# Row maxima and decays of a gated recurrence: spread over the partitions by DMA instead of by selector products

**Trace summary.** How to read it: one execution, slowest core, us unless ns; L and a number is a source line. 1 busy time by engine, 2 the same in 40 slices (tenths; PEclk the granted TensorE clock), 3 DMA queues, 4 the chain that set the end, 5 groups by cost and what they waited for, 6 DMA issues and landing times.

```text
span 1763.5 us, 39449 instructions
## 1 busy us (share of the span) xinstructions
PE 1686.4 (96%) x13560; PEld 1492.8 (85%) x13560; DVE 1384.1 (78%) x3123; ACT 722.0 (41%) x1761; POOL 1092.0 (62%) x1574
## 2 busy tenths in 40 slices
PE   7899999999999999999999999999999999999996
PEld 5788888888888888888888888888888888888885
DVE  4687878787878887877888887888887888787874
ACT  3444333444433444434444434444433444433341
POOL 7176565676565666565666565667566667656564
PEclk9999999999999999999999999999999999999997
DMA  7000000000000000000000000000000000000000
GB/s 224 7 10 13 9 6 12 12 9 12 9 6 12 12 9 12 9 6 12 12 9 12 9 7 11 12 9 12 12 9 6 12 12 9 12 9 6 13 7 7
DMA packets 26378, 26.73 MB, mean 15 GB/s; under 512 B 4320, under 2 KB 22624, under 8 KB 26352
## 3 DMA queue, kind: packets, MB, share of 16 engines
q1 hardware_dynamic: 23888, 26.39, 4.8%
q10 hardware_dynamic: 2464, 0.01, 0.1%
HBM read 18.00 MB, written 8.39 MB: 15 GB/s over the span
## 4 chain that ended last, share of the span: by engine, by line
POOL 37%; PE 34%; issue 18%; DVE 5%; POOLq 2%; ACT 0%; DVEq 0%; ACTq 0%
POOL mh_sc L1229 6%; POOL hid L1239 5%; PE ring L726 5%; POOL hid L1235 4%; PE ring L728 4%; PE ring L727 4%; PE ring L804 4%; PE num_ps L868 4%; PE ring L805 4%; PE ring L806 4%; POOL hid L1240 3%; POOL kact_lo L1179 3%; POOL kact L1173 2%; POOL sr L1199 2%; POOL base L1165 2%
## 5 line engine op out<-in xcount | busy, mean ns | idle before, releaser
L1108 ACT ACTIVATE dec<-sc_ps,cols_aw 128x128 f32<-128x128 f32 x512 | 139.0, 382 | 392.6 <-PE sc_ps L815 392.6
L1193 POOL TENSOR_SCALAR_AFFINE_SELECT dec<-dec 128x1024 f32<-128x1024 f32 x64 | 70.2, 1096 | 179.2 <-ACT dec L1108 169.2
L1199 POOL TENSOR_TENSOR sr<-sr,mhg_all 128x512 f32<-128x512 f32 x64 | 81.8, 1278 | 118.1 <-DVE sk L1451 118.1
L726 PE MATMUL ring<-xc_hi,wk_hi 128*128 128x256 f32 x512 | 148.0, 289 | 0.0
L727 PE MATMUL ring<-xc_lo,wk_hi 128*128 128x256 f32 x512 | 145.3, 284 | 0.0
L728 PE MATMUL ring<-xc_hi,wk_lo 128*128 128x256 f32 x512 | 145.1, 283 | 0.0
L728 PE MATMUL ring<-xc_hi,wq_lo 128*128 128x256 f32 x512 | 144.8, 283 | 0.0
L726 PE MATMUL ring<-xc_hi,wq_hi 128*128 128x256 f32 x512 | 144.8, 283 | 0.0
L727 PE MATMUL ring<-xc_lo,wq_hi 128*128 128x256 f32 x512 | 144.8, 283 | 0.0
L1447 DVE TENSOR_TENSOR sk<-ring,bs_all 128x512 f32<-128x512 f32 x64 | 44.3, 692 | 114.5 <-PE ring L806 114.5
L1185 POOL TENSOR_TENSOR base<-base,xa 128x512 f32<-128x512 f32 x32 | 41.0, 1282 | 144.2 <-DVE xa L1417 144.2
(11 more groups left out here) (263 smaller groups left out, 5930.4 us busy)
## 6 DMA issues: line engine op xcount, KB each, us to landing
xin<-in_L_attn_x_dram SPq DMA_DIRECT2D x32, 256.0 KB, 2.8
out_dram<-base SPq DMA_DIRECT2D x64, 128.0 KB, 1.7
stage<-in_L_attn_W_q_dram SPq DMA_DIRECT2D x1, 1024.0 KB, 7.4
stage<-in_L_attn_W_k_dram SPq DMA_DIRECT2D x1, 1024.0 KB, 10.3
stage<-in_L_attn_W_v_dram SPq DMA_DIRECT2D x1, 1024.0 KB, 6.6
stage<-in_L_attn_W_o_dram SPq DMA_DIRECT2D x1, 1024.0 KB, 8.8
stage<-in_L_attn_W_skip_dram SPq DMA_DIRECT2D x1, 1024.0 KB, 11.0
ul<-in_L_attn_W_up_l_dram SPq DMA_DIRECT2D x1, 512.0 KB, 4.9
```

The costliest lines, as they stand in the source:

```text
L726: pe.matmul(dst, w[0], act[0], start=first, stop=False, skip_group_check=True)
L1108: ins = nc.scalar.activation(dec[:, j, i, :], sc_ps[:, j, i * T:(i + 1) * T], ACT.Exp, scale=-1.0, bias=cols_aw[:, c, hd:hd + 1])
L1199: nc.gpsimd.tensor_tensor(sr[c][:], sr[c][:], mhg_all[:], ALU.mult).then_inc(gain_ready, 1)
```

**Timings so far.**

- runs: 1764.94 us median of 3, 1764.36 to 1765.54
- profiled execution: 1765.26 us, of which the span of the trace is 1763.5
- TensorE, products: busy 1686.4 us, 96% of the span
- VectorE: busy 1384.1 us, 78%
- POOL: busy 1092.0 us, 62%
- ScalarE: busy 722.0 us, 41%
- DMA: 26.73 MB in all; after the weights are loaded the queues are idle but for some 10 GB/s

**Computes.**

```python
def step(carry, inp):
    c, n, m = carry
    qt, kt, vt, it, ft = inp
    m_t = jnp.maximum(ft + m, it)
    ie = jnp.exp(it - m_t)
    fe = jnp.exp(ft - m_t + m)
    c = fe * c + ie * einsum('bhd,bhe->bhde', vt, kt)
    n = fe * n + ie * kt
    num = einsum('bhde,bhe->bhd', c, qt)
    den = jnp.maximum(jnp.sum(n * qt, -1, keepdims=True), 1.0)
    return ((c, n, m_t), num / den)
```

**Change tried.** SP writes row_M to a scratch in DRAM, waits until it is there, and reads it back with four DMAs that each repeat rows of it on all 128 partitions, straight into dec, which now has a buffer for each chunk. ScalarE's exponentials work in place on dec and wait for these DMAs. The same is done with row_g, into a new g_all, from which VectorE takes the decays. `maxima`, `decay`, `parts`, `sel` and the decay's place in the ring go. The wait of k_tokens in chunk 0 is new, and TensorE waits on q_dec directly. SP's loop is written out.

```diff
-            with nc.Fori(0, B - 1, engines=[sp.engine], hint_back_edge=True) as b:
+            spread_rows(True, 0)
+            for b in range(B - 1):
                 body(b, False)
...
+            def spread_rows(first, n):
+                sp.wait_ge(dve_front_step, ROW_STEPS * (n + 1))
+                if not first:
+                    for c in range(2):
+                        sp.wait_ge(m_spread[c], 32 * n)
+                sp.dma_start(rows_dram[0], row_M[:]).then_inc(m_saved, 16)
+                sp.wait_ge(m_saved, 16 * (n + 1))
+                for c in range(2):
+                    if not first:
+                        sp.wait_ge(num_filled, 2 * n + (c - 1))
+                    for j in range(2):
+                        rows = rows_dram[0][j:H:2, c * T:(c + 1) * T]
+                        sp.dma_start(dec[c][:, j], rows.partition_broadcast(T)).then_inc(m_spread[c], 16)
+                sp.wait_ge(exp_rows_ready, 2 * n + 2)
+                if not first:
+                    sp.wait_ge(g_spread, 32 * n)
+                sp.dma_start(rows_dram[1], row_g[:]).then_inc(g_saved, 16)
+                sp.wait_ge(g_saved, 16 * (n + 1))
+                if not first:
+                    sp.wait_ge(q_dec_ready, 2 * n)
+                for j in range(2):
+                    p = slice(HD * j, HD * (j + 1))
+                    sp.dma_start(g_all[p], rows_dram[1][j:H:2, :].partition_broadcast(HD)).then_inc(g_spread, 16)
...
                         sp.dma_start(out_dram[tile_of(b, h, c)], base[h][:, c, :]).then_inc(out_stored[c], 16)
+                        if c == 0 and not (last and h == 1):
+                            spread_rows(False, b * 2 + (h + 1))
...
                         tokens(kind, b, h, c, "r", xa_t[h], wr, KD)
-                        maxima(b, h, c, n)
                         tokens(kind, b, h, c, "skip", xc, ws, KP)
-                        decay(kind, b, h, c, n)
                         k_tokens(kind, b, h, c)
...
             def k_tokens(kind, b, h, c):
+                if c == 0:
+                    pe.wait_ge(decays_ready[0], tile_of(b, h, 0) + 1)
...
+                act.wait_ge(m_spread[c], 32 * (n + 1))
                 for j in range(2):
-                    act.wait_ge(sc_filled[j], sc_use(b, h, c, 1, j))
                     for i in range(4):
                         hd = 2 * i + j
-                        ins = nc.scalar.activation(dec[:, j, i, :], sc_ps[:, j, i * T:(i + 1) * T], ACT.Exp,
+                        ins = nc.scalar.activation(dec[c][:, j, i, :], dec[c][:, j, i, :], ACT.Exp,
                                                    scale=-1.0, bias=cols_aw[:, c, hd:hd + 1])
-                    ins.then_inc(sc_emptied[j], 1)
+                    ins.then_inc(decays_ready[j], 1)
...
-                bank, emptied = filled(kind, b, ("decay", h, c))
-                d = bank.rearrange("p (j t) -> p j t", j=PAIRS)
+                if c == 0:
+                    dve.wait_ge(g_spread, 32 * (b * 2 + (h + 1)))
+                d = g_all[:, :, c * T:(c + 1) * T]
                 nc.vector.tensor_copy(carry[:], d[:, :, T - 1])
-                nc.vector.tensor_tensor(q_dec[:], q_t[:, :, c * T:(c + 1) * T], d, ALU.mult).then_inc(emptied, 1)
+                nc.vector.tensor_tensor(q_dec[:], q_t[:, :, c * T:(c + 1) * T], d, ALU.mult).then_inc(q_dec_ready, 1)
...
                 gate_rows(kind, b, r, n, h, link)
-                parts(m_parts, row_M[:], link)
-                dve.wait_ge(exp_rows_ready, 2 * n + 2)
-                parts(g_parts, row_g[:], link)
```

More of the change, by code:

```diff
@@ L36, in ring_order @@
         front = kind == "body" or h == 0
-        out += [(p, h, 0) for p in ("r", "skip", "decay", "kt", "v")]
-        out += [(p, h, 1) for p in ("o", "r", "skip", "decay", "kt")]
+        out += [(p, h, 0) for p in ("r", "skip", "kt", "v")]
+        out += [(p, h, 1) for p in ("o", "r", "skip", "kt")]
         out += [(p, h + 1, 0) for p in ("xf", "xa")] if front else []
@@ L352, in _ @@
                 nc.gpsimd.memset(ident[:], 0.0).then_inc(const_ready, 1)
-                nc.gpsimd.memset(sel[:], 0.0).then_inc(const_ready, 1)
-                pool.wait_ge(const_ready, 2)
+                pool.wait_ge(const_ready, 1)
                 nc.gpsimd.affine_select(out=ident[:], in_=ident[:], compare_op=ALU.not_equal, fill=1.0, base=0,
                                         pattern=[[-1, T]], channel_multiplier=1).then_inc(const_ready, 1)
[L358 to L362, removed]
                 steps = [0]
@@ L583, in mlstm_rwkv_block @@
         th_r = k_w
-        dec = sb("dec", [T, 2, PAIRS, T])
+        dec = [sb(f"dec{c}", [T, 2, PAIRS, T]) for c in range(2)]
+        g_all = sb("g_all", [T, PAIRS, HALF])
+        rows_dram = nc.dram_tensor("row_scratch", [2, H, HALF], F32, kind="Internal").ap()
         v_sb = sb("v_sb", [T, H * HW])
@@ L628, in mlstm_rwkv_block @@
         exp_rows_ready = sem("exp_rows_ready")
-        parts_ready = sem("parts_ready")
+        m_saved = sem("m_saved")
+        g_saved = sem("g_saved")
+        m_spread = [sem(f"m_spread{c}") for c in range(2)]
+        g_spread = sem("g_spread")
+        decays_ready = [sem(f"decays_ready{j}") for j in range(2)]
+        q_dec_ready = sem("q_dec_ready")
         sc_filled = [sem(f"sc_filled{j}") for j in range(2)]
@@ L656, in mlstm_rwkv_block @@
         pool_tile_step = sem("pool_tile_step")
-        SC_TURNS = (3, 2)
-        SC_USES = (3 * 4 - 1, 2 * 4)
+        SC_TURNS = (2, 1)
+        SC_USES = (2 * 4 - 1, 4)
+        ROW_STEPS = 4
         def sc_use(b, h, c, k, j):
@@ L807, in tokens @@
                 mm.then_inc(filled, 1)
[L809 to L817, removed]
             def scores(b, h, c):
@@ L856, in numerators @@
                 pe.wait_ge(num_emptied, t + 1)
-                emptied(kind, b, ("decay", h, c))
+                pe.wait_ge(q_dec_ready, t + 1)
                 for j in range(PAIRS):
@@ L864, in numerators @@
                 for i in range(2):
-                    pe.wait_ge(sc_emptied[i], sc_free(b, h, c, 2, i))
+                    pe.wait_ge(sc_emptied[i], sc_free(b, h, c, 1, i))
                     for j in range(PAIRS):
                         hd = 2 * j + i
-                        mm = pe.matmul(num_ps[:, i, j * HW:(j + 1) * HW], dec[:, i, j, :],
+                        mm = pe.matmul(num_ps[:, i, j * HW:(j + 1) * HW], dec[c][:, i, j, :],
                                        v_sb[:, hd * HW:(hd + 1) * HW], start=False, stop=True, skip_group_check=True)
@@ L1189, in mask @@
                 for j in range(2):
-                    pool.wait_ge(sc_emptied[j], sc_free(b, h, c, 1, j))
+                    pool.wait_ge(decays_ready[j], tile_of(b, h, c) + 1)
                 settle(pool, pool_settled)
-                d = dec[:].rearrange("p j i t -> p (j i) t")
+                d = dec[c][:].rearrange("p j i t -> p (j i) t")
                 nc.gpsimd.affine_select(out=d, in_=d, compare_op=ALU.is_ge, fill=0.0, base=0,
@@ L1278, in _ @@
         def _(dve):
[L1280 removed]
+            FRONT_STEPS = ROW_STEPS
             def filled(kind, b, use):
@@ L1386, in gate_rows @@
                                                   initial=row_m[h][:, 0:1], op0=ALU.add, op1=ALU.max))
+                if kind != "first":
+                    dve.wait_ge(m_saved, 16 * n)
                 nc.vector.tensor_tensor(rows_aw[0:H, :], row_i[:], row_F[:], ALU.subtract)
@@ L1475, in weigh_scores @@
                 for j in range(2):
-                    dve.wait_ge(sc_filled[j], sc_use(b, h, c, 2, j))
-                    nc.vector.tensor_tensor(dec[:, j], sc_ps[:, j, :].rearrange("p (i t) -> p i t", i=PAIRS),
-                                            dec[:, j], ALU.mult).then_inc(sc_emptied[j], 1)
+                    dve.wait_ge(sc_filled[j], sc_use(b, h, c, 1, j))
+                    nc.vector.tensor_tensor(dec[c][:, j], sc_ps[:, j, :].rearrange("p (i t) -> p i t", i=PAIRS),
+                                            dec[c][:, j], ALU.mult).then_inc(sc_emptied[j], 1)
             def v_copy(kind, b, h, c):
```

23 lines of the change are left out of this document (5 added, 18 removed).

**Effect.** Change in run time: -1.8%.

The changed kernel takes 1733.43 us (median of 4 runs, 1733.02 to 1734.39); before took 1764.87 on the same chip. The ratio is 0.9822, 95% interval 0.9805 to 0.9839: 31.4 us less, where 28.5 were forecast. The profiled execution took 1734.39 with a span of 1732.6.

A forecast was written before the change was run, and what follows sets the result against it. A loop from TensorE's skip product of chunk 1 through VectorE and POOL back to ffn_v was taken as the bound. Maxima's 0.92 us x 31 halves, other terms 0, gave 28.5 us off, so 1736; range 1721 to 1840.

The forecast's parts named there:

- Maxima, 0.92 us a half: TensorE loses eight maxima products a chunk ahead of the skip product, 0.46 us in each of two chunks; all counted.
- Decay products, 0 (0.09 at most): TensorE loses four decay products a chunk, 0.24 us, behind the skip product; counted 0, at most 0.09 in chunk 0.
- VectorE's small instructions, 0: VectorE loses ten instructions cutting rows into bf16 parts, some 3.5 us a half, off the loop: counted 0.
- (a): ScalarE's exponentials read spread rows from SBUF instead of PSUM and, freed of a 2.67 us wait, end no later: 0.
- (b): TensorE's k_tokens of chunk 0 now waits for the first four exponentials; 0 if the first maxima land by about 822.
- (c): VectorE's decayed queries now have two SBUF operands; in chunk 1 they take silu's stall: 0 net, 0.5 us either way.
- rival 2: Chance 0.08: POOL and VectorE eat the gain, the second SBUF operand costing 0.89 us a half in chunk 1; 1764 us.
- (d): The DMAs on SP's queue, saves and spreads of maxima and decays, bring the decays on time with 1.2 us left.
- M + G: Moving times of the maxima's and the decays' spreads, taken as 4.8 and 1.6, 6.4 us; on time below about 7.6.
- Rival 1: Chance 0.37: decays arrive late behind the maxima's spreads in SP's queue, 2.4 to 4.4 us; 1811 to 1873 us.
- Rival 3: Chance 0.05: the saving only lengthens TensorE's wait for POOL's kact_lo, by 1.4 us; 1765 us.
- the sign that I gave for the forecast: TensorE waits only at kact_lo, near 1.6 us a half, and up to 0.2 at the dec operand.

The follow-up runs named there:

- the weighing-first run: The changed kernel, with VectorE in chunk 1 weighing the key tokens ahead of the carry copy and the decayed queries: 1732.74 us, ratio 0.9822.
- The two detour runs: The changed kernel with one or three more 8 KB saves, each waited for, ahead of the decay save: 1736.97 us (0.984) and 1935.45 us (1.0997).
- the fastest kernel: The changed kernel, with the carry copy and decayed queries of chunk 1 moved ahead of the skip on VectorE: 1716.98 us, ratio 0.9733.
- the run whose spreads nobody reads: The kernel with only the maxima by DMA, with decays also saved and spread into an unread buffer: 1718.81 us, ratio 0.9746.

**Why the prediction came out.**

The time (1736 forecast, 1733.43 measured) and the half (near 51.6, 51.57 measured) are right. The terms behind them are not all of the right size.

- **Maxima, 0.92 us a half: mis-sized.** Alone they bring 46 us, and from kact_lo to kact_lo a half takes 51.26 us where it took 52.62: 1.36 less. TensorE's 0.92 is in it. With the rest, 0.44, goes that an earlier skip takes silu out of the mask's way and, with that, POOL's product on hid out of silu's; what each of the two is worth there wasn't measured apart. I had seen silu's long case, but I priced its end only together with the new operand, and didn't look at what POOL loses.
- **Decay products, 0 (0.09 at most): right.** 0.1 a half in the run with a quarter of them. **VectorE's small instructions, 0: right**, 1.0001.
- **(a) and (b), 0: borne out.** No engine waits for the maxima's spreads, and k_tokens' wait isn't among TensorE's waits.
- **(c) The stall changes places, 0 net: right in sum, wrong in place.** I said that the decayed queries would take it. They took 0.68 throughout; the copy ahead of them was stalled, and that stall cost nothing, as the weighing-first run shows. What cost is POOL's hid: 1.47 us beside silu before, 1.54 beside the decayed queries after, 1.04 beside neither. So the prediction's 0 was a gain of about 0.5 a half from the maxima and a loss of 0.4 from the decays (1733.4 - 1720.2 = 13 us over 31). My loop had VectorE alone set the pace from the skip product to the gated skip; in chunk 1 of the changed kernel POOL's work from the mask to base sets it, as the runs with the weighing first and with the decayed queries early show. That the gain and the loss nearly cancel, and the time came within 3 us of the forecast, is luck. My rival 2 named the right pair of engines and the wrong victim; its price, 0.89, was VectorE's.
- **(d) On time, 1.2 us to spare: right.** M + G was smaller than taken: 30 ns a packet of 512 B, not 37, and the decays come some 2.1 us ahead of their use. The two detour runs bracket the margin: with one more round trip three carry copies wait, with three all 32.
- **Rival 1** didn't occur; its price was too low if anything. 2.7 us late, inside its 2.4 to 4.4, is (2.7 - 0.92) x 31 = 55 us by its sum, 1820, and the execution that shows it took 1913.73. The lower clock is no part of that sum. **Rival 3** didn't occur: the wait for kact_lo stayed at 1.4. But the sign that I gave for the forecast, 1.6 there, didn't show either: the 0.2 sits at v_sb, where it came to 0.46. It was not what set the time: in the run with the weighing first that wait is gone from all halves but one, other waits of TensorE are longer, and the time is the same. The 9.2 us for kact, which the sign didn't allow for either, stand in the fastest kernel too (9.0).

The Trainium skill, page "SBUF — State Buffer", section "Who interferes with whom", says that whichever of VectorE and GpSimd issues first keeps the shared ports for its whole instruction and the other fully blocks. Both directions are here: the mask ahead of the carry copy (1.07 us for 0.15), and the decayed queries ahead of hid (1.54 for 1.04). I had applied it to VectorE alone. The same section counts a copy among the operations that can take both ports, which agrees with a copy of one SBUF operand stalling (1.07 us from g_all, 0.15 from PSUM beside the same mask); and it says that DMAs don't contend with compute engines, which agrees with the run whose spreads nobody reads.

What stays open: why the granted clock fell behind some of TensorE's waits and not behind others (rows below), and how much of the losses in those runs it makes; and 0.17 of the 0.63 us ahead of the mask of chunk 1, where the maxima products of chunk 0 account for 0.46.

**What to carry to other kernels.**

Price an operand that moves from PSUM to SBUF on both engines that meet there: the stall that hurts may be the other engine's, and the visible one may be free. When an edit looks like "two changes, no net", run each half alone: here one half was worth 46 us and the other cost 13 until the instruction was moved into a stretch where VectorE waited anyway. A DMA round trip through DRAM was free here as long as it had slack, so measure the slack by making it late on purpose.

**What was unexpected of the hardware.**

A copy of 128x4 floats from SBUF takes 0.16 us alone and up to 1.07 beside POOL's mask, as long as the mask has still to run. And a wait of TensorE was in places followed by a stretch at half the clock. In the run with the decays alone by DMA, stretches of 2 us (length, busy time of PE, PEld, DVE, ACT and POOL, granted clock, DMA share, GB/s):

```profile
158.00:160.00 2.00, 0.87 (x16) 0.73 (x14) 2.00 (x5) 0.52 (x2) 1.84 (x3) 1.00 0.03 8
160.00:162.00 2.00, 1.86 (x13) 1.87 (x14) 1.89 (x8) 0.29 (x1) 2.00 (x2) 0.78 0.00 0
162.00:164.00 2.00, 2.00 (x11) 2.00 (x11) 1.48 (x6) 0.97 (x2) 1.72 (x2) 0.50 0.21 22
164.00:166.00 2.00, 2.00 (x11) 2.00 (x11) 2.00 (x7) 0.36 (x1) 0.32 (x1) 0.50 0.32 110
166.00:168.00 2.00, 2.00 (x12) 2.00 (x11) 0.62 (x5) 0.48 (x2) 1.72 (x6) 0.51 0.00 0
168.00:170.00 2.00, 2.00 (x19) 2.00 (x19) 0.45 (x1) 1.84 (x4) 1.32 (x7) 1.00 0.00 0
```

TensorE was busy for 0.87 of 2 us at the full 2.4 GHz, and then ran at 1.2 GHz for most of the next 8 us (0.78, 0.50, 0.50, 0.51 of full speed) before the clock came back. Not every such wait was followed by this: from 128 to 130 us of the same run TensorE was busy for 0.60 of the 2 us, and the clock stayed at 1.00 up to the stretch shown. As the mean granted clock is 0.961 in that run and 0.928 with three detours, against 0.991 before, some of their loss is probably this.
